# Chosen keys and values projected head by head over column groups, the keys turned by one transpose

## The chip, the cores and the metric

One core of a Trainium2 chip runs the whole program. The metric is device time in microseconds: the median of three executions of the kernel before is 1634.5 us (1634.48 to 1635.63). The core has TensorE (PE; its weight loads are listed apart as PEld), VectorE (DVE), ScalarE (ACT), GpSimd (POOL) and the queue of SyncE (SP), which issues the DMAs here.

## What is computed

x is 8 batches of 512 tokens by 128 features. The program is a feed-forward block, an attention block and the feed-forward block again, each added to x. The attention has 16 heads and three branches that share the queries; the middle one, over 32 chosen tokens, is what the change is about:

```
scores = (x @ w_imp)[..., 0]
_, idx = jax.lax.top_k(scores, KEEP)            # KEEP = 32
idx = jnp.sort(idx, axis=1)
sel = jnp.take_along_axis(x, idx[:, :, None], axis=1)
ks = (sel @ w_selk).reshape(B, KEEP, N_HEAD, NOPE + ROPE_D)   # 32 + 64 features a head
vs = (sel @ w_selv).reshape(B, KEEP, N_HEAD, V_HEAD)          # 32 features a head
ks = concat([ks[..., :NOPE], rope(ks[..., NOPE:], cos, sin)])
a1 = attn(q, k1, v1, causal); a2 = attn(q, ks, vs); a3 = attn(q, kw, vw, causal)
out = (gate_0 * a1 + gate_1 * a2 + gate_2 * a3) @ w_proj
```

Everything is float32, but for the causal mask.

## The kernel before

**Iterations and slots.** An iteration (`it`) is one batch and one group of four heads (`g`, 0 to 3), so there are 32. Each is cut into 20 slots (`n`). In a slot PE does the slot's extra units (`extras`), one step of the causal scores (`score_step`, L596 to L604), and the transposes of the probabilities of four slots earlier (`transpose_step`, L617). DVE takes the row maxima (L1263, L1268), ACT the exponentials (L791), POOL scales the probabilities by the inverse sums (`normalise_step`, L980), and DVE and ACT in turn move the transposed ones out of PSUM (L1282, L806). The weighted values (L628) run in two bursts, in slots 6 and 16. Every engine runs its list in the order written; semaphores join them. The next batch is prepared beside this (`make`, numbers s = 20 g + n), the last feed-forward block also (`finish`); the last four iterations have nothing to prepare.

**Banks.** Units outside the scores share two PSUM banks in turn: `SEQ` is their order, and `begin` makes unit i wait until unit i-2 has been read (`read_by`). `REGULAR` says which unit stands in which slot.

**The chosen tokens.** Once a batch, in the iteration with g = 3, DVE ranks the chosen tokens, PE turns the row of codes into columns (unit `codes`, L554, slot 14), DVE makes one-hot matrices with the 32 columns repeated four times (L1196), PE gathers the tokens with them (unit `gather`, L561, slot 16), and ACT copies them to `selb`, features by 4 x 32 tokens (L849).
In slot 17 of each iteration PE projects them for the next one (unit `kv`, `chosen_projections`): three matmuls give the keys by feature, 128 rows (four heads by 32) by 32 tokens (L650), and one gives the values by token (L652):

```
for j in range(3):
    pe.matmul(o[:, j * KEEP:(j + 1) * KEEP], wcs_s[:, j * 128:(j + 1) * 128], selb[:, 0:KEEP], ...)
ended(pe.matmul(o[:, 128:256], selb[:], wcs_s[:, 384:512], ...), "kv")
```

DVE then forms four rotary products (L1226 to L1235), copies the unrotated third to `s_out` (L1243) and writes the gated block-diagonal values `vbd` (L1244). POOL adds the products in slot 18 (L948, L950). SP spreads `s_out` to `ksh`, where each head's 96 features lie on 96 partitions, with twelve copies of 4 KB (`chosen_heads`, called from `mid`). In slot 6 of the next iteration PE takes the chosen scores from it (unit `s2t`, L639): four matmuls, one a head, each into its own 32 rows of the bank, as the weighted values of L628 also are.

**SP's order.** `mid` spreads queries and first keys for the next iteration, loads wq, does `chosen_heads`, loads wcs; `head` then waits for the window keys of the next iteration, spreads them and loads the other weights.

Of the kernel before, what the change touches and what calls it, by code (L numbers as in the profile page):

```python
# [8 lines left out]
ALU = mybir.AluOpType  # L9
ACT = mybir.ActivationFunctionType  # L10
# [57 lines left out]
def moved_by(n):  # L68
# [4 lines left out]
CUT = 11  # L73
REGULAR = {0: [("kw_x1", 0)], 1: [("kw_x2", 0)], 2: [("kw_n", 0)], 4: [("v1", 0)], 6: [("s2t", 0)], 7: [("out", -1), ("vw", 0)],
           8: [("s2", 0)], 9: [("q_x1", 1)], 10: [("q_n", 1)], 11: [("q_x2", 1)], 12: [("p2t", 0)], 13: [("k1_n", 1)],
# [49 lines left out]
def macaron_kernel(nc, x, wr_t, wk_t, wv_t, mu_r, mu_k, w_lat, w_gate, w_imp, g_q, g_kv,  # L125
                   wc, wq, wl, wp, ident_c, mask_c, block_c, iota_c, cosk_c, sink_c,
                   coskr_c, sinkr_c, out):
    with ExitStack() as ctx:
# [29 lines left out]
        def shared(rows, width, stage):  # L158
# [9 lines left out]
        block_m = sb("block_m", [128, 128])  # L168
        iota = sb("iota", [128, 128])
        wlat_s = sb("wlat_s", [128, LAT])  # L170
        cosk, sink = (sb(n, [128, T]) for n in ("cosk", "sink"))
# [35 lines left out]
        ckb = sb("ckb", [KVL + ROPE, T])  # L207
        selb = sb("selb", [128, 128])
        gb = sb("gb", [128, 3])
# [3 lines left out]
        w_out = shared(128, 3 * T, "heads")  # L213
        s_out = sb("s_out", [128, 3 * KEEP])
        k_out = sb("k_out", [128, T])
# [26 lines left out]
                                          "rank", "code", "codel", "onehot", "selb")}  # L242
        s_xz = sem("s_xz")
        s_zero, s_gb, s_ident, s_ffn, s_scaled = (sem(n) for n in ("s_zero", "s_gb", "s_ident", "s_ffn", "s_scaled"))
# [23 lines left out]
                   "kw_n": (s_kwn, 1, 1), "vw": (s_vw, 1, 1), "s2t": (s_s2t, 1, 1), "s2": (s_d2, 1, 1),  # L268
                   "p2t": (s_p2t, 1, 1),
                   "out": (s_x2, 1, 2), "a_xt": (M["xt"], 1, 1), "a_k": (M["kr"], 1, 1), "a_r": (M["sig"], 1, 1),  # L270
# [16 lines left out]
        def unit_done(now, name, d=0):  # L287
# [8 lines left out]
        late = [(cosk[:], cosk_c), (sink[:], sink_c), (iota[:], iota_c), (block_m[:], block_c),  # L296
                (m_latn[:, 0:128], mask_c)]
        N_FFN = 16 * len(ffn_weights)
        N_CONST = 16 * (len(consts) + 1)
# [20 lines left out]
        def _(sp):  # L320
# [61 lines left out]

            def chosen_heads(it):
                sp.wait_ge(s_ksn, it + 1)
                sp.wait_ge(s_adds, 2 * it + 2)
                for j in range(3):
                    spread(ksh, s_out[:, j * KEEP:(j + 1) * KEEP], 32 * j, KEEP, s_ksh)

            def window_heads(it):
# [8 lines left out]
            load_wcw(0)  # L398
            load_wp(0)
            load_x(1, s_xin)  # L400
            load_nqb(0)
# [4 lines left out]
            load_wq(1)  # L406
            chosen_heads(0)
            sp.wait_ge(*unit_done(NOW0, "kv"))
            load_wcs(1)

            def mid(now):
                new = now.made is not None and now.g == G - 1
                next_heads(now.it + 1, (now.g + 1) % 2, now.it * NS + NS // 2, now.made if new else None)
                end = now.made is None and now.g == G - 2
                if not end:
                    load_wq((now.g + 2) % G)
                sp.wait_ge(*unit_done(now, "s2t"))
                chosen_heads(now.it + 1)
                if not end:
                    load_wcs((now.g + 2) % G)  # L420

# [43 lines left out]
            for loaded, count in ((s_wq, ITERS), (s_wl, ITERS), (s_wcs, ITERS), (s_wcw, ITERS), (s_wp, ITERS),  # L465
                                  (s_nqb, B), (s_ckb, B), (s_xtb, B), (s_krope, B * HG),
                                  (s_qh, 3 * HG * ITERS), (s_k1h, HG * ITERS), (s_ksh, 3 * HG * ITERS),
                                  (s_kwh, 3 * HG * ITERS)):
                sp.wait_ge(loaded, 16 * count)

        @block.tensor
        def _(pe):
# [31 lines left out]
            def make(now, name):  # L504
# [29 lines left out]
                elif name == "imp":  # L534
                    ended(pe.matmul(begin(now, name)[0:1, :], wimp_s[:], m_xt2[:], start=True, stop=True), name)
                elif name == "tr_q":
                    pe.wait_ge(M["latn"], 2 * c + 1)
                    o = begin(now, name)
                    for n in range(NT):
                        m = pe.transpose(o[0:QL, n * 128:(n + 1) * 128], m_latn[:, n * LAT:n * LAT + QL], ident[:])  # L540
                    ended(m, name)
                elif name == "tr_k":
                    pe.wait_ge(M["latn"], 2 * c + 2)
                    pe.wait_ge(M["krope"], 2 * c + 2)
                    o = begin(now, name)
                    for n in range(NT):
                        m = pe.transpose(o[0:KVL + ROPE, n * 128:(n + 1) * 128],
                                         m_latn[:, n * LAT + QL:(n + 1) * LAT], ident[:])
                    ended(m, name)
                elif name == "codes":  # L550
                    pe.wait_ge(M["code"], c + 1)
                    o = begin(now, name)
                    for n in range(NT):
                        m = pe.matmul(o[:, n:n + 1], m_kr[0:1, n * 128:(n + 1) * 128], ident[0:1, 0:1],  # L554
                                      start=True, stop=True)
                    ended(m, name)
                elif name == "gather":
                    pe.wait_ge(M["onehot"], c + 1)
                    o = begin(now, name)
                    for n in range(NT):  # L560
                        m = pe.matmul(o[:, 0:128], m_xn2[:, n * 128:(n + 1) * 128], m_xk[:, n * 128:(n + 1) * 128],  # L561
                                      start=(n == 0), stop=(n == NT - 1))
                    ended(m, name)
# [70 lines left out]
            def chosen_scores(now):  # L634
                pe.wait_ge(s_ksh, 16 * 3 * HG * (now.it + 1))
                qh = qh2[now.g % 2]
                o = begin(now, "s2t")
                for h in range(HG):
                    m = pe.matmul(o[h * KEEP:(h + 1) * KEEP, :], ksh[:, h * KEEP:(h + 1) * KEEP],  # L639
                                  qh[:, h * T:(h + 1) * T], start=True, stop=True)  # L640
                ended(m, "s2t")

            def chosen_projections(now, d):
# [4 lines left out]
                o = begin(now, "kv", d)  # L648
                for j in range(3):
                    pe.matmul(o[:, j * KEEP:(j + 1) * KEEP], wcs_s[:, j * 128:(j + 1) * 128], selb[:, 0:KEEP],  # L650
                              start=True, stop=True)
                ended(pe.matmul(o[:, 128:256], selb[:], wcs_s[:, 384:512], start=True, stop=True), "kv")  # L652

# [8 lines left out]
            def extras(now, n):  # L662
# [8 lines left out]
                if n == 2:  # L671
                    window_features(now, "kw_n")
                if n == 4:
                    if now.first:
# [103 lines left out]
        def _(act):  # L778
# [31 lines left out]
            def make(now, s):  # L810
# [36 lines left out]
                if s == 76:  # L847
                    act.wait_ge(*unit_done(now, "gather"))
                    act.activation(selb[:], bank_of(now, "gather")[:, 0:128], ACT.Copy).then_inc(M["selb"], 1)  # L849

# [19 lines left out]
            def extras(now, n):  # L870
                it = now.it
                if n == 2:
                    take(now, "kw_n", w_out[:, 0:T], s_kwn)
                if n == PV_OLD:
                    take(now, "s2t", p2t[:], s_s2t)
# [65 lines left out]
        def _(pool):  # L941
# [18 lines left out]
            def rotate_chosen(it):  # L960
                if it:
                    pool.wait_ge(s_ksh, 16 * 3 * HG * it)
                pool.wait_ge(s_ropes, it + 1)
                for half in range(2):
                    rotate(half, rope_s, s_out, KEEP, s_adds)

# [80 lines left out]
        def _(dve):  # L1047
# [56 lines left out]
            def make(now, s):  # L1104
# [88 lines left out]
                if s == 75:  # L1193
                    dve.wait_ge(M["codel"], c + 1)
                    for n in range(NT):
                        m = dve.tensor_scalar(m_xk[:, n * 128:(n + 1) * 128], iota[:], m_code[:, n:n + 1], None,  # L1196
                                              ALU.is_equal)
# [38 lines left out]

            def chosen_keys_and_values(now, d, first=False):
                first_products(now, "kv", d, rope_s, KEEP, KEEP)
                second_products(now, "kv", d, rope_s, KEEP, 2 * KEEP, s_ropes)
                if not first:  # L1240
                    dve.wait_ge(s_ksh, 16 * 3 * HG * (now.it + d))
                o = bank_of(now, "kv", d)
                dve.tensor_copy(s_out[:, 0:KEEP], o[:, 0:KEEP]).then_inc(s_ksn, 1)  # L1243
                dve.scalar_tensor_tensor(out=vbd[:], in0=o[:, 128:256], scalar=gb[:, 1:2], in1=block_m[:],  # L1244
                                         op0=ALU.mult, op1=ALU.mult).then_inc(s_vbd, 1)
# [139 lines left out]
            dve.wait_ge(s_gb, 1)  # L1385
            chosen_keys_and_values(NOW0, 0, first=True)
            slots(NOW0, range(CUT))
# [73 lines left out]
```

## Time and profile before

| | |
|---|---|
| median of 3 executions | 1634.5 us |
| the profiled execution's own time | 1633.06 us |
| its span, first to last instruction | 1631.3 us |
| PE busy | 1576.5 us (97%) |
| POOL busy | 1337.4 us (82%) |
| DVE busy | 1247.8 us (76%) |
| ACT busy | 972.2 us (60%) |
| mean granted clock of TensorE, share of full | 0.982 |

Busy time is what the engine spent on instructions, with the overlap of matmuls in flight modelled, so a busy PE is not a full one. A float32 matmul shows as two passes, a transpose as one; the distance between starts of passes, not their length, is what PE's time is made of. Times in the rows are microseconds from the start of the span. The steady part repeats every four iterations.

### The profile page before, as it was taken

Reading aid. Unit: us, or ns where it says so; the run is one execution under the profiler, and the core shown is the slowest. Engines: PE = TensorE matmul, PEld = TensorE weight load, DVE = VectorE, ACT = ScalarE, POOL = GpSimd, SP = SyncE. Lnnn points to the kernel's source line nnn. Section 1 sums busy time; section 2 is a strip of 40 time slices with the busy share of each in tenths; the row PEclk is TensorE's granted clock in tenths of the full one; section 3 lists DMA queues with packets and bytes.
Section 4 is the critical chain, followed back from the end, with each engine's and each line's share of the span. In section 5 each row is a group of like instructions: output and inputs, shape, how many; then the busy total and the mean of one; then the engine's idle time right before and its main releaser. Section 6 shows DMA issues by size and latency. Waiting matters only on the chain.

```text
span 1631.3 us, 31465 instructions
## 1 busy us (share of the span) xinstructions
PE 1576.5 (97%) x10038; PEld 1030.6 (63%) x10038; DVE 1247.8 (76%) x3435; ACT 972.2 (60%) x2936; POOL 1337.4 (82%) x1257
## 2 busy tenths in 40 slices
PE   4999999999999999999999999999999999999995
PEld 2556666666666666666666666666666666666663
DVE  4678787788778787778868878778877879777763
ACT  2456565666557565566566666566556666556662
POOL 1588898888888898887988889888888889888883
PEclk7799999999999999999999999999999999999997
DMA  2421222221321222221221222221232221222220
GB/s 74 118 52 47 62 79 63 60 54 43 95 61 49 60 55 80 58 63 47 77 72 51 53 58 73 74 60 47 51 93 55 57 60 45 82 66 75 66 56 7
DMA packets 96963, 101.90 MB, mean 62 GB/s; under 512 B 37408, under 2 KB 55072, under 8 KB 96800
## 3 DMA queue, kind: packets, MB, share of 16 engines
q1 hardware_dynamic: 95248, 98.93, 23.0%
q8 instruction: 83, 1.36, 0.3%
q10 hardware_dynamic: 1552, 0.95, 0.2%
q14 instruction: 80, 0.66, 0.1%
HBM read 27.95 MB, written 2.10 MB: 18 GB/s over the span
## 4 chain that ended last, share of the span: by engine, by line
PE 75%; DVE 16%; POOL 6%; issue 2%; ACT 1%; DMA 1%; SPq 1%; POOLq 0%; DVEq 0%; ACTq 0%
PE bank L596 26%; PE bank L617 13%; PE bank L502 9%; PE bank L628 8%; PE bank L498 7%; POOL probs L980 4%; DVE negmax L1268 3%; PE bank L601 2%; DVE probs_t L1282 2%; PE bank L639 2%; DVE negmax L1263 1%; PE bank L712 1%; PE bank L492 1%; PE bank L650 1%; DVE p L1253 1%
## 5 line engine op out<-in xcount | busy, mean ns | idle before, releaser
L980 POOL TENSOR_SCALAR probs<-probs,linv 128x256 f32<-128x256 f32 (+3 forms) x1024 | 1122.2, 1108 | 221.9 <-DVE linv L1291 218.3
L791 ACT ACTIVATE probs<-bank,negmax 128x256 f32<-128x256 f32 (+3 forms) x1024 | 534.5, 527 | 518.6 <-DVE negmax L1268 399.9
L596 PE MATMUL bank<-heads 96*128 96x128 f32 (+3 forms) x2048 | 667.0, 438 | 0.0
L1268 DVE TENSOR_REDUCE negmax<-bank 128x1 f32<-128x128 f32 (+2 forms) x768 | 367.2, 505 | 152.8 <-PE bank L604 95.6
L596 PEld LDWEIGHTS bank<-heads 96*128 96x128 f32 x2048 | 319.9, 191 | 160.4 <-issue 133.2
L617 PEld LDWEIGHTS bank<-ident,probs 128*128 128x128 f32 x2560 | 288.6, 141 | 169.6 <-issue 135.8
L617 PE MATMUL bank<-ident,probs 128*128 128x128 f32 x2560 | 385.7, 273 | 6.5 <-ACT probs_t L806 3.9
L791 ACT ACTIVATION_READ_ACCUMULATOR probs<-bank,negmax 128x1 f32 x1024 | 203.5, 199 | 0.0
L1282 DVE COPY probs_t<-bank 128x512 f32<-128x512 f32 (+2 forms) x384 | 179.6, 495 | 1.8 <-PE bank L617 1.8
L806 ACT ACTIVATE probs_t<-bank 128x128 f32<-128x128 f32 (+2 forms) x384 | 159.7, 454 | 1.8 <-PE bank L617 1.8
L1263 DVE TENSOR_REDUCE negmax<-bank 128x2 f32<-128x512 f32 x128 | 87.9, 686 | 52.1 <-PE bank L601 50.0
L601 PE MATMUL bank<-mask_b,ident_b 128*128 128x256 bf16 x384 | 105.4, 275 | 0.0
L1291 DVE RECIPROCAL linv<-lsum 128x2 f32<-128x2 f32 (+1 forms) x640 | 97.8, 153 | 2.0 <-ACT probs L791 1.9
L502 PE MATMUL bank<-xtb,wcw_s 128*128 128x512 f32 x192 | 99.3, 599 | 0.0
L502 PE MATMUL bank<-nqb,wq_s 96*128 96x512 f32 x186 | 95.8, 596 | 1.5 <-DVE p L1253 1.5
L948 POOL TENSOR_TENSOR heads<-heads 128x512 f32<-128x512 f32 x64 | 81.6, 1276 | 8.8 <-DVE heads L1235 8.8
L950 POOL TENSOR_TENSOR heads<-heads 128x512 f32<-128x512 f32 x64 | 87.4, 1366 | 0.0
L628 PE MATMUL bank<-probs_t,vw 128*32 128x512 f32 (+3 forms) x1024 | 76.9, 442 | 0.8 <-DVE probs_t L1282 0.8
L628 PE MATMUL bank<-probs_t,v 128*32 128x512 f32 (+3 forms) x1024 | 75.6, 436 | 0.0
L781 ACT ACTIVATE p2t<-bank 128x512 f32<-128x512 f32 x64 | 38.0, 593 | 44.7 <-PE bank L639 44.7
L604 PEld LDWEIGHTS bank<-mask_b,ident_b 128*128 128x128 bf16 x256 | 24.8, 97 | 61.8 <-issue 61.8
L601 PEld LDWEIGHTS bank<-mask_b,ident_b 128*128 128x128 bf16 x384 | 37.7, 98 | 37.5 <-issue 0.6
(164 smaller groups left out, 1883.6 us busy)
## 6 DMA issues: line engine op xcount, KB each, us to landing
heads<-heads SPq DMA_DIRECT2D x768, 64.0 KB, 2.0
wcs_s<-in_wc SPq DMA_DIRECT2D x32, 256.0 KB, 3.0
wcw_s<-in_wc SPq DMA_DIRECT2D x32, 256.0 KB, 2.7
heads<-k_out SPq DMA_DIRECT2D x128, 64.0 KB, 2.0
ksh<-s_out SPq DMA_DIRECT2D x384, 4.0 KB, 1.7
wq_s<-in_wq SPq DMA_DIRECT2D x32, 144.0 KB, 2.4
heads<-m_ck SPq DMA_DIRECT2D x32, 128.0 KB, 2.1
x_all<-in_x SPq DMA_DIRECT2D x8, 256.0 KB, 4.5
```

The source lines that it names most:

```text
L498: m = pe.matmul(o[:, n * 128:(n + 1) * 128], src[:, n * 128:(n + 1) * 128], w, start=True, stop=True)
L502: ended(pe.matmul(begin(now, name, d)[:], w, src, start=True, stop=True), name)
L596: pe.matmul(o[:, at:at + w], qh[:, h * T + qt * 128:h * T + w], (k1h, kwh)[a][:, h * T:h * T + w], start=(at == 0), stop=False)
L601: m = pe.matmul(blocks[:, ends[0]:ends[1] + 1:ends[1] - ends[0], :], ident_b[:], mask_b[:, None, :].broadcast_to([128, 2, 128]), start=Fal ...
L617: m = pe.transpose(o[:, k * 128:(k + 1) * 128], probs[:, p + k * 128:p + (k + 1) * 128], ident[:])
L628: m = pe.matmul(o_bank[32 * h:32 * h + 32, k * 128:T], v[:, k * 128 + 32 * h:k * 128 + 32 * h + 32], keys_of(a, h, k), start=False, stop=( ...
L791: m = act.activation(probs[:, p + at:p + at + w], s_bank[S_BANK[n]][:, at:at + w], ACT.Exp, bias=negmax[:, r:r + 1], accum_out=lsum[:, i:i ...
L806: m = act.activation(place(a, h, 1, qt)[:, 0], src[:, at:at + w].rearrange("p (k q) -> p k q", q=128), ACT.Copy)
L980: m = pool.tensor_scalar(cols, cols, linv[:, i + j:i + j + 1], None, ALU.mult)
L1263: m = dve.tensor_reduce(negmax[:, r:r + NT + 1:NT], src[:].rearrange("p (j k) -> p j k", j=2), axis=AX.X, op=ALU.max, negate=True)
L1268: m = dve.tensor_reduce(negmax[:, r:r + 1], src[:, at:at + w], axis=AX.X, op=ALU.max, negate=True)
L1282: m = dve.tensor_copy(place(a, h, 1, qt)[:, 0], src[:, at:at + w].rearrange("p (k q) -> p k q", q=128))
```

## The change

Each of the four heads gets a matmul of its own in `kv`: 32 tokens, which are now the stationary side, by its 128 features (96 of the key, 32 of the value), written to its 32 rows of the bank. So keys and values come by token. The rotation is done by token, with two products over 64 columns and a table `turn` that is made once at the start out of eight small loads. The keys are turned to features by one transpose of 128 x 96 (new unit `kst`, slot 3 of the next iteration), which ACT copies to `ksh`; the twelve copies of SP are gone, and SP's waits around them. `selb`, the one-hot matrices and the gather are 32 columns wide instead of 128, and `codes` uses transposes instead of matmuls.

```diff
--- before.py
+++ after.py
...
-REGULAR = {0: [("kw_x1", 0)], 1: [("kw_x2", 0)], 2: [("kw_n", 0)], 4: [("v1", 0)], 6: [("s2t", 0)], 7: [("out", -1), ("vw", 0)],
+REGULAR = {0: [("kw_x1", 0)], 1: [("kw_x2", 0)], 2: [("kw_n", 0)], 3: [("kst", 0)], 4: [("v1", 0)], 6: [("s2t", 0)], 7: [("out", -1), ("vw", 0)],
...
+        turn_r = sb("turn_r", [128, 2 * HALF])
+        turn = sb("turn", [128, 2 * 2 * HALF])
...
-        selb = sb("selb", [128, 128])
+        selb = sb("selb", [128, KEEP])
-        s_out = sb("s_out", [128, 3 * KEEP])
+        s_out = sb("s_out", [128, DK])
...
-                   "p2t": (s_p2t, 1, 1),
+                   "p2t": (s_p2t, 1, 1), "kst": (s_ksh, 1, 1),
...
+        turns = [(turn_r[32 * h:32 * h + 32, j * HALF:(j + 1) * HALF], t[0:KEEP, 0:HALF])
+                 for h in range(HG) for j, t in enumerate((coskr_c, sinkr_c))]
...
-            def chosen_heads(it):
-                sp.wait_ge(s_ksn, it + 1)
-                sp.wait_ge(s_adds, 2 * it + 2)
-                for j in range(3):
-                    spread(ksh, s_out[:, j * KEEP:(j + 1) * KEEP], 32 * j, KEEP, s_ksh)
...
+            for dst, src in turns:
+                sp.dma_start(dst, src).then_inc(s_turnl, 16)
...
             load_wq(1)
-            chosen_heads(0)
             sp.wait_ge(*unit_done(NOW0, "kv"))
...
                     load_wq((now.g + 2) % G)
-                sp.wait_ge(*unit_done(now, "s2t"))
-                chosen_heads(now.it + 1)
                 if not end:
+                    sp.wait_ge(*unit_done(now, "kv", 1))
                     load_wcs((now.g + 2) % G)
...
-                        m = pe.matmul(o[:, n:n + 1], m_kr[0:1, n * 128:(n + 1) * 128], ident[0:1, 0:1],
-                                      start=True, stop=True)
+                        m = pe.transpose(o[:, n:n + 1], m_kr[0:1, n * 128:(n + 1) * 128], ident[0:1, 0:1])
-                        m = pe.matmul(o[:, 0:128], m_xn2[:, n * 128:(n + 1) * 128], m_xk[:, n * 128:(n + 1) * 128],
+                        m = pe.matmul(o[:, 0:KEEP], m_xn2[:, n * 128:(n + 1) * 128], m_xk[:, n * KEEP:(n + 1) * KEEP],
...
-                pe.wait_ge(s_ksh, 16 * 3 * HG * (now.it + 1))
+                pe.wait_ge(s_ksh, now.it + 1)
...
-                for j in range(3):
-                    pe.matmul(o[:, j * KEEP:(j + 1) * KEEP], wcs_s[:, j * 128:(j + 1) * 128], selb[:, 0:KEEP],
-                              start=True, stop=True)
-                ended(pe.matmul(o[:, 128:256], selb[:], wcs_s[:, 384:512], start=True, stop=True), "kv")
+                weights = wcs_s[:].rearrange("p (j c) -> p j c", j=4)
+                for h in range(HG):
+                    m = pe.matmul(o[32 * h:32 * h + 32, 0:128], selb[:], weights[:, :, 32 * h:32 * h + 32],
+                                  start=True, stop=True)
+                ended(m, "kv")
+            def chosen_keys_turned(now):
+                pe.wait_ge(s_ksn, now.it + 1)
+                pe.wait_ge(s_adds, 2 * now.it + 2)
+                ended(pe.transpose(begin(now, "kst")[0:DK, 0:128], s_out[:], ident[:]), "kst")
...
+                if n == 3:
+                    chosen_keys_turned(now)
...
-                    act.activation(selb[:], bank_of(now, "gather")[:, 0:128], ACT.Copy).then_inc(M["selb"], 1)
+                    act.activation(selb[:], bank_of(now, "gather")[:, 0:KEEP], ACT.Copy).then_inc(M["selb"], 1)
...
+                if n == 3:
+                    act.wait_ge(*unit_done(now, "kst"))
+                    act.activation(ksh[:], bank_of(now, "kst")[0:DK, 0:128], ACT.Copy).then_inc(s_ksh, 1)
...
-                if it:
-                    pool.wait_ge(s_ksh, 16 * 3 * HG * it)
-                for half in range(2):
-                    rotate(half, rope_s, s_out, KEEP, s_adds)
+                x1c, x2s, x1s, x2c = (rope_s[:, j * HALF:(j + 1) * HALF] for j in range(4))
+                pool.tensor_tensor(s_out[:, NOPE:NOPE + HALF], x1c, x2s, ALU.subtract).then_inc(s_adds, 1)
+                pool.tensor_tensor(s_out[:, NOPE + HALF:DK], x1s, x2c, ALU.add).then_inc(s_adds, 1)
...
-                        m = dve.tensor_scalar(m_xk[:, n * 128:(n + 1) * 128], iota[:], m_code[:, n:n + 1], None,
+                        m = dve.tensor_scalar(m_xk[:, n * KEEP:(n + 1) * KEEP], iota[:, 0:KEEP], m_code[:, n:n + 1], None,
...
-            def chosen_keys_and_values(now, d, first=False):
-                first_products(now, "kv", d, rope_s, KEEP, KEEP)
-                second_products(now, "kv", d, rope_s, KEEP, 2 * KEEP, s_ropes)
-                if not first:
-                    dve.wait_ge(s_ksh, 16 * 3 * HG * (now.it + d))
+            def chosen_keys_and_values(now, d):
+                dve.wait_ge(*unit_done(now, "kv", d))
-                dve.tensor_copy(s_out[:, 0:KEEP], o[:, 0:KEEP]).then_inc(s_ksn, 1)
-                dve.scalar_tensor_tensor(out=vbd[:], in0=o[:, 128:256], scalar=gb[:, 1:2], in1=block_m[:],
+                for j in range(2):
+                    m = dve.tensor_tensor(rope_s[:, j * 64:(j + 1) * 64], o[:, NOPE:DK], turn[:, j * 64:(j + 1) * 64],
+                                          ALU.mult)
+                m.then_inc(s_ropes, 1)
+                dve.tensor_copy(s_out[:, 0:NOPE], o[:, 0:NOPE]).then_inc(s_ksn, 1)
+                values = o[:, None, DK:DK + VH].broadcast_to([128, HG, VH])
+                dve.scalar_tensor_tensor(out=vbd[:].rearrange("p (j d) -> p j d", j=HG), in0=values,
+                                         scalar=gb[:, 1:2], in1=block_m[:].rearrange("p (j d) -> p j d", j=HG),
...
-            chosen_keys_and_values(NOW0, 0, first=True)
+            dve.wait_ge(s_turnl, 16 * len(turns))
+            for at, src in ((0, turn_r[:]), (2 * HALF, turn_r[:, HALF:2 * HALF]), (3 * HALF, turn_r[:, 0:HALF])):
+                m = dve.tensor_scalar(turn[:, at:at + src.shape[1]], src, float(H), None, ALU.mult)
+            m.then_inc(s_turn, 1)
+            dve.wait_ge(s_turn, 1)
+            chosen_keys_and_values(NOW0, 0)
```

PE, slot 17 (the unit `kv` between the transposes of slot 16 and the scores of slot 17), before:

```order
L604 MATMUL bank<-mask_b,ident_b 128x128
L617 MATMUL bank<-ident,probs 128x128 x4
L650 MATMUL bank<-selb,wcs_s 128x32 x3
L652 MATMUL bank<-wcs_s,selb 128x128
L596 MATMUL bank<-heads 128x256 x2
```

and with the change:

```order
L601 MATMUL bank<-mask_b,ident_b 128x128
L614 MATMUL bank<-ident,probs 128x128 x4
L648 MATMUL bank<-wcs_s,selb 32x128 x4
L593 MATMUL bank<-heads 128x256 x2
L598 MATMUL bank<-mask_b,ident_b 128x2x128
```

The place is the same: three matmuls of 32 columns and one of 128 have become four of 128 columns that fill 32 rows each.

PE, slots 2 to 4 of the next iteration, before:

```order
L502 MATMUL bank<-xtb,wcw_s 128x512
L596 MATMUL bank<-heads 128x256 x2
L601 MATMUL bank<-mask_b,ident_b 128x2x128
L617 MATMUL bank<-ident,probs 128x128 x4
L596 MATMUL bank<-heads 128x512
L604 MATMUL bank<-mask_b,ident_b 128x128
L617 MATMUL bank<-ident,probs 128x128 x4
L498 MATMUL bank<-wl_s,ckb 128x128 x4
```

and with the change:

```order
L500 MATMUL bank<-xtb,wcw_s 128x512
L593 MATMUL bank<-heads 128x256 x2
L598 MATMUL bank<-mask_b,ident_b 128x2x128
L614 MATMUL bank<-ident,probs 128x128 x4
L656 MATMUL bank<-ident,s_out 96x128
L593 MATMUL bank<-heads 128x512
L601 MATMUL bank<-mask_b,ident_b 128x128
```

The new transpose stands ahead of the scores of slot 3. As it takes a bank in the turn of the two, it waits for the second rotary product of the window keys (unit `kw_x2`), the values of slot 4 (unit `v1`, L498) now wait for ACT's copy of `kw_n`, and `s2t` waits for ACT's copy to `ksh`.

SP, one `mid` and the spreading after it, before:

```order
L361 DMA heads<-heads 32x512 x4
L361 DMA heads<-k_out 32x512 x4
L361 DMA heads<-heads 32x512 x8
L333 DMA wq_s<-in_wq 96x384
L361 DMA ksh<-s_out 32x32 x12
L339 DMA wcs_s<-in_wc 128x512
L361 DMA heads<-heads 32x512 x12
```

and with the change:

```order
L365 DMA heads<-heads 32x512 x4
L365 DMA heads<-k_out 32x512 x4
L365 DMA heads<-heads 32x512 x8
L337 DMA wq_s<-in_wq 96x384
L343 DMA wcs_s<-in_wc 128x512
L365 DMA heads<-heads 32x512 x12
```

Twelve issues are gone from between the loads of wq and wcs; the rest keeps its order.

## Rows read from the trace of the kernel before

**Rows 1.** Waits of PE: line and releaser, total us, times, longest.

```profile
PE bank L617 <- ACT probs_t L806: 3.9, 15, 0.7
```

**Rows 2.** Chain of waits, 800 to 1030 us: start, us, what.

```profile
820.52 1.05 PE bank L554 x8
...
854.66 0.69 DVE negmax L1263
...
877.99 0.09 DVE rope_s L1226
...
887.95 0.63 PE bank L617 x4
...
1014.96 1.05 PE bank L554 x8
```

**Rows 3.** Timeline of PE around kv of g = 3: start, us, what.

```profile
829.93 0.27 PE L617 MATMUL bank<-ident,probs 128*128 128x128 f32 x1
830.04 0.75 PE L650 MATMUL bank<-selb,wcs_s 128*128 128x32 f32 x6
...
830.93 0.38 PE L596 MATMUL bank<-heads 96*128 96x256 f32 x1
```

**Rows 4.** Timeline of PE, way into L628 in slot 16, and its last part.

```profile
825.19 0.27 PE L617 MATMUL bank<-ident,probs 128*128 128x128 f32 x1
825.39 0.64 PE L628 MATMUL bank<-probs_t,v 128*32 128x512 f32 x4
...
827.35 0.40 PE L628 MATMUL bank<-probs_t,v 128*32 128x128 f32 x8
827.68 0.38 PE L561 MATMUL bank<-m_xk,m_xn 128*128 128x128 f32 x1
```

**Rows 5.** Chain, g = 0: units of 512 columns without and with column tiles.

```profile
835.29 0.86 PE bank L502 x2
...
849.45 0.86 PE bank L639 x8
```

**Rows 6.** Chain: four transposes of 128 x 128.

```profile
100.59 0.44 PE bank L492 x4
```

**Rows 7.** Chain, start: DVE's products of 128 columns.

```profile
33.83 0.80 DVE m_kr L1160 x4
```

**Rows 8.** Timeline of SP, iteration 1: the twelve copies to ksh.

```profile
105.28 7.78 SPq L361 DMA_DIRECT2D ksh<-s_out x12
```

**Rows 9.** Timeline of all engines, slots 2 to 4 of g = 1.

```profile
886.85 0.67 DVE L1235 TENSOR_TENSOR heads<-bank,cosk 128x512 f32<-128x512 f32 x1
...
888.42 1.02 PE L596 MATMUL bank<-heads 96*128 96x512 f32 x2
...
888.83 0.59 ACT L781 ACTIVATE heads<-bank 128x512 f32<-128x512 f32 x1
...
889.78 0.28 PE L498 MATMUL bank<-wl_s,ckb 96*128 96x128 f32 x1
```

**Rows 10.** Timelines of ACT and PE, slots 3 to 5 of g = 3.

```profile
992.21 0.22 ACT L791 ACTIVATION_READ_ACCUMULATOR probs<-bank,negmax 128x1 f32 x1
...
992.76 0.71 PE L596 MATMUL bank<-heads 96*128 96x128 f32 x3
```

**Rows 11.** Timelines of POOL and PE, slots 17 and 18 of g = 2.

```profile
975.80 1.67 POOL L943 TENSOR_TENSOR m_rms<-m_ms,power 128x8 f32<-128x8 f32 x1
...
978.04 1.74 POOL L980 TENSOR_SCALAR probs<-probs,linv 128x384 f32<-128x384 f32 x1
...
980.01 0.49 PE L617 MATMUL bank<-ident,probs 128*128 128x128 f32 x3
```

**Rows 12.** Start: timelines of SP and PE, and issues to landing (median us).

```profile
53.58 0.59 SPq L361 DMA_DIRECT2D heads<-heads  x1
...
56.38 1.27 PE L596 MATMUL bank<-heads 96*128 96x128 f32 x3
...
heads<-heads SPq DMA_DIRECT2D x768, 64.0 KB, 2.0
```

More of the change, by code:

```diff
@@ L242, in macaron_kernel @@
                                           "rank", "code", "codel", "onehot", "selb")}
-        s_xz = sem("s_xz")
+        s_xz, s_turn, s_turnl = (sem(n) for n in ("s_xz", "s_turn", "s_turnl"))
         s_zero, s_gb, s_ident, s_ffn, s_scaled = (sem(n) for n in ("s_zero", "s_gb", "s_ident", "s_ffn", "s_scaled"))
@@ L466, in _ @@
                                   (s_nqb, B), (s_ckb, B), (s_xtb, B), (s_krope, B * HG),
-                                  (s_qh, 3 * HG * ITERS), (s_k1h, HG * ITERS), (s_ksh, 3 * HG * ITERS),
+                                  (s_qh, 3 * HG * ITERS), (s_k1h, HG * ITERS),
                                   (s_kwh, 3 * HG * ITERS)):
```

## The prediction

> **What bounds the kernel now.** I began with the waits of PE: the longest stand in the start and the end, the third is 3.9 us in fifteen waits for ACT [rows 1], and none of the 18 rows names a DMA. So PE, 97% busy, runs from one matmul to the next, and its time is the sum of the distances between the starts of passes. A pass that vanishes is worth its distance where PE is what others wait for, and where that is, the chain of waits tells. A round of four iterations, from codes to codes, is 194.44 us. In it the chain runs along PE to 854.66, leaves to DVE there, goes over POOL and over DVE's products for the chosen keys at 877.99, and is back on PE only at 887.95 [rows 2]. That stretch begins in slot 7 of g = 0 and ends in slot 2 of g = 1, so it holds the `kv` unit of g = 0. Behind it the chain stays with PE to the next codes, but for DVE's work in slots 7 to 14 of g = 3.
>
> **The `kv` unit on PE.** From the last transpose ahead (829.93) to the first score behind (830.93) it takes 1.00 us: six passes of 32 columns, 0.10 apart although 32 columns are short, and two of 128 [rows 3]. The new unit has eight passes of 128 columns, each head in its own 32 rows. The nearest row is the last part of L628, of the same shape: eight such passes take 827.35 to 827.68, 0.33 us with the way out; the way in, from a transpose to the first pass, takes 0.20 [rows 4]. So 0.53 in place of 1.00: **-0.47 us**. That four heads share the time is seen at L639 too, whose eight passes of 512 columns cost 0.86, as much as the two of one L502 [rows 5]. Upper bound: if the passes came one by one at 0.11, it would be 0.20 + 7 x 0.11 + 0.20 = 1.17, a loss of 0.17. A smaller doubt is that each head reads its weights in four pieces of 32 columns, which no row shows; at twice the distance it would be 0.20 + 2 x 0.33 = 0.86. I take full speed, as the row nearest in shape has it.
>
> One rule speaks against the change. The rows show that going into or out of column tiles costs 0.20 from start to start where 0.11 is usual [rows 3, 4], so 0.18 a visit, and this is in the 0.53. The Trainium skill, TensorEngine Tiling (Array Packing), section Key Properties, says that a change of the tiling mode drains TensorE. Taken as a full emptying, an estimate with the 0.27 us that a transpose lasts in these rows, each switch would cost 0.16 more than the usual distance, 0.14 a visit beyond what the rows give, some 4 us in all, and the sum would be -6 where the rows make it -10.3. Rows and rule agree that a switch costs; the rows have the smaller price, and I go by them.
>
> **The new transpose.** Four transposes cost 0.44 [rows 6], so one adds **+0.11** an iteration. It lies on PE's path everywhere, in g = 1 too (slot 3 follows 887.95).
>
> **Codes and gather.** The eight passes of the codes take 1.05 [rows 2]; as four transposes they save four distances of 0.11, **-0.45** a batch, on the chain; bounds -0.2 and -0.6. The gather keeps eight passes, and fewer columns leave the 0.10 of [rows 3]: nothing.
>
> **DVE.** Four products of 32 columns, 0.09 to 0.10 each [rows 2], become two of 64. Products of 128 columns take 0.20 each [rows 7]; in between I take 0.13, so **-0.13** an iteration, bounds 0 and -0.2. Copy and values stay. This counts only in g = 0, where the chain passes. The narrower one-hots lie beside PE's work: nothing.
>
> **POOL, SP, ACT.** POOL's two sums keep their size. SP loses twelve issues, 7.78 us [rows 8]; PE waits for no DMA, so nothing follows. ACT gets a copy of 128 columns in slot 3, ahead of that slot's exponential; 512 columns take 0.59 [rows 9], so some 0.2 us. In g = 3 this exponential ends at 992.43, and PE takes the bank at 992.76 [rows 10]: 0.33 of room, and 0.11 by which PE comes later. It fits, barely.
>
> **New waits.** The transpose waits for DVE's second window product; in g = 1, the tightest, that ends at 887.52, and PE comes to slot 3 at 888.42. Then `v1` waits for ACT's `kw_n`, done at 889.42, and PE is there at 889.78 [rows 9]. Both have room. If PE did wait there, the scores and transposes of slots 3 and 4 are queued behind it, and DVE's maxima wait for these.
>
> **What is kept.** Per round: `kv` of g = 1 and g = 3 in full, -0.94. `kv` of g = 0 lies off the chain; DVE gives -0.13. In g = 2 POOL is close: it works without a gap from 975.80 on, its scaling ends at 978.04 + 1.74 = 979.78, and PE takes that up at 980.01 [rows 11]. Less the hand-over, about 0.1, PE gains 0.15 there and not 0.47. Codes -0.45, four transposes +0.44. Sum -0.94 - 0.13 - 0.15 - 0.45 + 0.44 = -1.23; seven rounds, **-8.6**. The last four iterations prepare nothing: three `kv` and four transposes, -1.41 + 0.44, **-1.0** (other end 0). At the start codes and `kv` are shorter too, but the first scores, at 56.38, need the last copy of queries, issued at 53.58 and landing 2.0 later [rows 12]: at most 0.8 sooner, taken as **-0.75** (other end 0). The eight loads and the table of `turn` lie in idle time of SP and DVE there. Total -10.3. The profiled execution took 1633.06, so 1622.7; the median of the runs is 1.4 above it: 1624.
>
> **The rivals.** (a) *All of PE's saving passes*: POOL in g = 2 and the stretch over DVE in g = 0 yield as well. Then 31 x (0.47 - 0.11) + 7 x 0.45 + 0.75 = 15.1, giving 1619.4. For it: those chains begin at events of PE that move forward too. Against it: POOL's work of [rows 11] begins before this `kv` is done.
> (b) *The hand-over of the keys stops PE.* DVE, POOL, PE, ACT and PE again now work in a row, and the turn of the two banks is tighter by one unit. From 0.31 us of new waiting an iteration nothing is left: about 1634; at 0.2 it is 1630. Against it the room in [rows 9, 10], for it that 0.33 is little.
> (c) *Slower: the four heads don't share the time.* The place is `kv`; it decides from a length of about 1.0 us, where the codes alone pay the transposes. At 1.17 each iteration costs 0.28 more, 31 x 0.28 - 7 x 0.45 = +5.5: 1640. [rows 5] speaks against it; for it only that the pieces of 32 columns are new.
> (d) *`kv` doesn't get shorter*, as the loads of weights bind it and not the columns: 31 x 0.11 - 3.15, within 1 us of no change, 1634. [rows 4] is against it.
>
> **How the numbers follow.** Forecast 0.62, (a) 0.17, (b) 0.12, (c) 0.05, (d) 0.04. The range takes in the forecast with its bounds (pieces at twice the distance cost 0.33 in the seventeen places that count, 5 to 6 us: 1630), (a) with cheaper codes, 1617, and the lighter half of (b), 1630.5; 0.15 to 0.2 is left out. A measurement here tells 0.2%, 3.3 us, from no change. Faster by more: the forecast, (a) and half of (b), 0.85. Within it: (d) and most of the other half of (b), 0.09. Slower: (c) and the rest of (b), 0.06.
>
> **What would show it.** In the new profile: 0.53 us from the last transpose to the first score around `kv`, its passes starting four together; one pass for `kst` without idle time ahead; four passes of codes in about 0.5; PE idle on POOL for some 0.3 in slot 18 of g = 2; rounds of 193.2. I am wrong if `kv` takes 0.8 or more, if PE waits ahead of the new transpose, `v1` or `s2t`, or if a round shrinks by less than 0.5.

## The result, and the profile after

The changed kernel takes 1631.1 us (median of 11 executions, 1628.3 to 1632.8), the kernel before 1635.6 beside it (11, 1634.2 to 1636.8): a ratio of 0.9971, 95% interval 0.9963 to 0.9979. That is 4.5 us less where 10.3 were forecast, and outside the range (1617 to 1630.5) on its slow side. The profiled execution took 1631.37 us, its span is 1629.6.

The work repeats every four iterations, so a first table shows where the steady part moved: the distance from the first pass of `kw_x1` in one iteration to that in the next, median over the steady rounds, against what the prediction's own terms give for it.

| iteration with | before | after | moved | forecast |
|---|---|---|---|---|
| g = 0 | 46.13 | 46.21 | +0.08 | -0.02 |
| g = 1 | 50.95 | 51.43 | **+0.48** | -0.36 |
| g = 2 | 50.11 | 49.88 | -0.23 | -0.04 |
| g = 3 | 47.25 | 46.38 | -0.87 | -0.81 |
| round | 194.44 | 193.90 | -0.54 | -1.23 |

Seven rounds give -3.8, the three last steps -0.23 each, and the start nothing that lasts; that is the 4.5. (The two profiled spans themselves lie only 1.7 apart, as iteration 1 begins 2.2 later in the profile after; experiment 7 looks at that.) One iteration of four went the wrong way.

The waits of PE in the profile after (line and releaser, total us, times, longest), the ones that answer to [rows 1] and one that has no counterpart there:

```profile
PE bank L496 <- ACT ksh L882: 6.6, 7, 0.9
PE bank L614 <- ACT probs_t L812: 3.2, 10, 0.7
PE bank L614 <- ACT probs_t L808: 2.0, 6, 0.3
```

The first line is new: seven times, once a round, PE waits 0.94 us at L496 for ACT's copy of the turned keys. The unit is `a_r`, which prepares the next batch in slot 4 of g = 1. The timeline of PE there (start, us, what, and in brackets the idle time ahead and its releaser):

```profile
888.60 0.27 PE L656 MATMUL bank<-ident,s_out 128*96 128x128 f32 x1
888.71 1.02 PE L593 MATMUL bank<-heads 96*128 96x512 f32 x2
...
890.07 1.06 PE L496 MATMUL bank<-wl_s,ckb 96*128 96x128 f32 x8
892.07 1.13 PE L496 MATMUL bank<-wr_s,m_xr 128*128 128x128 f32 x8 [0.94 <-ACT ksh L882]
```

The new transpose (L656) costs its 0.11 with no idle time, and so does not stop PE; nor does `v1` (890.07). But `a_r` is two places behind the transpose in the turn of the two banks, so it can't begin before ACT has emptied the transpose's bank. The chain of waits (start, us, what) shows why ACT is late there:

```profile
878.39 0.25 DVE rope_s L1250 x2
...
889.62 0.62 DVE negmax L1275
890.30 0.34 issue
890.63 0.65 ACT probs L797 x3
891.28 0.49 ACT probs_t L812
891.77 0.16 ACT ksh L882
891.93 0.14 issue
892.07 1.02 PE bank L496 x7
```

Before, the chain left DVE for PE in slot 2, at 887.95 [rows 2]. Now it stays on DVE up to the maxima of slot 3, passes through ACT, whose copy of the keys stands behind an exponential and an eviction, and comes to PE only in slot 4.

Around `kv` of g = 3, against [rows 3] (timeline of PE, start, us):

```profile
830.58 0.27 PE L614 MATMUL bank<-ident,probs 128*128 128x128 f32 x1
830.78 0.32 PE L648 MATMUL bank<-wcs_s,selb 128*32 128x128 f32 x4
830.91 0.29 PE L648 MATMUL bank<-wcs_s,selb 128*32 128x128 f32 x4
831.13 0.48 PE L593 MATMUL bank<-heads 96*128 96x256 f32 x1
831.45 0.38 PE L593 MATMUL bank<-heads 96*128 96x256 f32 x1
```

From the last transpose to the first score it is 0.56 where 1.00 stood before, and four heads do start together, twice. But the second score starts 0.32 behind the first, which was 0.22 before: 0.10 of the gain is given back right behind the unit. The kernel before has the same step behind its own unit in column tiles (a matmul in column tiles fills 32 rows of its bank, so four stand side by side), the chosen scores of [rows 5]. Timeline of PE, before:

```profile
850.24 0.70 PE L596 MATMUL bank<-heads 96*128 96x512 f32 x1
850.77 0.59 PE L596 MATMUL bank<-heads 96*128 96x512 f32 x1
851.20 0.22 PE L604 MATMUL bank<-mask_b,ident_b 128*128 128x128 bf16 x1
```

The first pass of 512 columns takes 0.53 to the next start, the second 0.43.

The codes, against the eight passes of [rows 2] (timeline of PE):

```profile
821.81 0.40 PE L552 MATMUL bank<-ident,m_kr 1*128 1x1 f32 x4
822.15 0.38 PE L593 MATMUL bank<-heads 96*128 96x128 f32 x1
```

The next unit starts 0.34 behind the first pass; before it was 0.98 (820.52 to 821.50). So 0.64 is saved, not 0.45: the four transposes of one column stand 0.06 to 0.09 apart.

### The profile page after: what moved, and what is told of

The parts are those of the page before. It is cut to its first block, busy times and chain, and to the rows that moved or that the text cites. A ratio compares the mean times of both kernels' runs of the same rounds, so it can differ in the third digit from the quotient of the medians.

```text
span 1629.6 us, 31029 instructions
## 1 busy us (share of the span) xinstructions
PE 1565.3 (96%) x10038; PEld 1006.4 (62%) x10038; DVE 1246.5 (76%) x3374; ACT 976.0 (60%) x2968; POOL 1332.7 (82%) x1257
## 4 chain that ended last, share of the span: by engine, by line
PE 72%; DVE 18%; POOL 6%; issue 2%; ACT 1%; DMA 1%; SPq 0%; POOLq 0%; DVEq 0%; ACTq 0%
PE bank L593 26%; PE bank L614 12%; PE bank L500 9%; PE bank L625 8%; PE bank L496 7%; POOL probs L989 5%; DVE negmax L1280 3%; PE bank L598 2%; DVE probs_t L1294 2%; DVE negmax L1275 2%; PE bank L636 2%; PE bank L718 1%; PE bank L490 1%; DVE p L1265 1%; PE bank L526 1%
```

## Experiments

All times stand beside runs of the kernel before on the same chip (1635.4 to 1635.7 us). Iterations are told apart as in the table above.

**1. The transpose two slots later.** `kst` on PE and its copy on ACT go to the end of slot 5, in g = 1 behind `a_k`, the next batch's unit there; the two calls move with the place in `SEQ`.

```diff
-REGULAR = {0: [("kw_x1", 0)], 1: [("kw_x2", 0)], 2: [("kw_n", 0)], 3: [("kst", 0)], 4: [("v1", 0)], 6: [("s2t", 0)], 7: [("out", -1), ("vw", 0)],
+REGULAR = {0: [("kw_x1", 0)], 1: [("kw_x2", 0)], 2: [("kw_n", 0)], 4: [("v1", 0)], 6: [("s2t", 0)], 7: [("out", -1), ("vw", 0)],
...
+KST_AT = 5
...
+            if n == KST_AT and it < ITERS:
+                seq.append(("kst", it))
```

> The changed kernel with the transpose of the chosen keys and its copy moved from slot 3 to the end of slot 5, behind the unit a_k; nothing else. Theory A (the new stop in g = 1 is the bank hand-over: a_r stands two units behind kst and waits for ACT's late copy of the keys): that wait of 0.9 us a time goes, the iteration of g = 1 falls from 51.43 to about 50.5, a round from 193.90 to about 193.0, and the time from 1631.1 to 1624 to 1626. Rival B (ACT itself is what is late in slots 3 to 5 of g = 1, and whoever comes next waits for it): PE waits as long at another unit of slots 4 to 6, a round stays within 0.2 of 193.9, 1630 to 1632.

It took 1625.4 us, ratio 0.9937 (0.9925 to 0.9949). g = 1 fell from 51.43 to 50.51, a round to 193.2. The timeline of PE at the same place:

```profile
883.05 1.06 PE L499 MATMUL bank<-wl_s,ckb 96*128 96x128 f32 x8
883.95 1.06 PE L499 MATMUL bank<-wr_s,m_xr 128*128 128x128 f32 x8
884.84 1.03 PE L596 MATMUL bank<-heads 96*128 96x128 f32 x4
```

`v1` and `a_r` follow on each other without a gap. Theory A holds: a wait of 0.94 us in one slot of four iterations was worth 5.7 us, and the sum of the forecast had missed by 5.8. The chain has changed too:

```profile
870.81 0.61 DVE negmax L1283
...
872.22 0.49 ACT probs_t L811
872.71 0.14 issue
872.85 0.63 PE bank L617 x4
```

It leaves DVE at the end of g = 0, ahead of DVE's products for the chosen keys, and from there runs on PE. In this run PE also waits for POOL's scaling, five of the six times in g = 2, 0.17 each, where the prediction had some 0.3:

```profile
PE bank L617 <- POOL probs L992: 1.5, 6, 0.7
```

In five of its seven rounds g = 2 takes 50.09 and in two 49.88. Other profiles fall on the one or the other too (the changed kernel 49.88 in six of seven, the kernel with the codes put back 50.10 in all). In these three profiles the rounds at 50.08 to 50.10 are the ones in which PE waits that 0.17 for POOL; what decides between the two levels was not found.

**2. The copy later on ACT.** Run 1 moved PE's unit and ACT's copy, so the copy's place ahead of an exponential could have been what cost the time.

```diff
-                if n == 3:
-                    act.wait_ge(*unit_done(now, "kst"))
-                    act.activation(ksh[:], bank_of(now, "kst")[0:DK, 0:128], ACT.Copy).then_inc(s_ksh, 1)
...
                     extras(now, n)
                     exp_step(now, n)
+                    if n == 3:
+                        act.wait_ge(*unit_done(now, "kst"))
+                        act.activation(ksh[:], bank_of(now, "kst")[0:DK, 0:128], ACT.Copy).then_inc(s_ksh, 1)
```

> The changed kernel with ACT's copy of the turned keys moved from in front of slot 3's exponential to behind it; PE's order and banks as in the change. The run with the transpose in slot 5 moved this copy too, so it left open whether the bank or the copy's place on ACT cost the time. Theory A (a_r waits for the bank that this copy empties): the exponential of slot 3 in g = 1 is one of 512 columns, about 0.68 from its start to the next, so a_r's stop grows from 0.94 to about 1.6, g = 1 goes from 51.43 to 51.9 to 52.1, 1634 to 1636. Rival B (what costs is the copy that delays the exponential by 0.16 in each slot 3): g = 1 gets shorter or stays, 1628 to 1631.

It took 1659.0 us, ratio 1.0143 (1.0127 to 1.0158): the direction of theory A, and far more than its size. The timeline of PE at that place in g = 1, and in the g = 2 behind it:

```profile
906.03 1.06 PE L496 MATMUL bank<-wl_s,ckb 96*128 96x128 f32 x8
908.88 1.59 PE L496 MATMUL bank<-wr_s,m_xr 128*128 128x128 f32 x8 [1.79 <-ACT ksh L909]
...
962.16 1.16 PE L496 MATMUL bank<-wl_s,ckb 96*128 96x128 f32 x8 [1.31 <-ACT ksh L909]
```

The stretches of PE in g = 1 (from:to, us, busy and instructions, granted clock, share of DMA, GB/s):

```profile
907.00:909.00 2.00, 0.21 (x2) 1.00 0.43 106
909.00:910.00 1.00, 1.00 (x7) 0.70 0.02 4
910.00:911.00 1.00, 1.00 (x6) 0.50 0.00 0
911.00:912.00 1.00, 1.00 (x3) 0.50 0.09 25
912.00:913.00 1.00, 1.00 (x7) 0.60 0.00 0
```

The stop of `a_r` grew by 0.85, where about 0.66 was expected. Behind it the granted clock was at half (1.2 of 2.4 GHz) for some 3.4 us (0.70 and 0.60 are the stretches in which it falls and rises); the iteration grew by 2.52, so the clock took the other 1.7: from `a_r` to the next unit PE needs 4.05 us where it needed 2.38. This comes in all seven rounds. And in g = 2, where `c_v`, a unit of the last feed-forward block, stands between the transpose and `v1`, `v1` itself is now stopped for 1.31 us (L496 at 962.16), with the clock at full behind it, and that iteration takes 51.47. Neither the half clock nor the stop of `v1` was in the expectation. Rival B is out.

**3. One visit to column tiles less.** `weighted_values(0)`, itself in column tiles, moves from slot 16 to slot 17, straight ahead of `kv`.

```diff
-PV_OLD, PV_NEW = 6, 16
+PV_OLD, PV_NEW = 6, 17
```

> The changed kernel with the weighted values of the window's first half moved from slot 16 to slot 17, straight ahead of kv, so that PE goes into column tiles and out of them once for both. Theory A (a visit to column tiles costs 0.09 on the way in and 0.19 at the way out and in the first scores behind): up to 0.2 us an iteration less than what the move itself does to the kernel before (next run), in all 3 to 6 us, and kv's passes start 0.11 behind the last pass of the weighted values. Rival B (the scores behind kv are longer for another reason): the passes in front and behind keep 0.20 and 1.0, no gain against the control.

It took 1624.5 us, ratio 0.9931 (0.9918 to 0.9945), 6.6 less than the changed kernel and more than theory A's 3 to 6. g = 1 and g = 3 each lost 0.33, not 0.2, and so did the last iterations with g = 0 and g = 2. The timeline of PE:

```profile
826.91 0.62 PE L625 MATMUL bank<-probs_t,v 128*32 128x256 f32 x12
827.34 0.40 PE L648 MATMUL bank<-wcs_s,selb 128*32 128x128 f32 x8
827.67 0.48 PE L593 MATMUL bank<-heads 96*128 96x256 f32 x1
```

`kv` follows 0.09 behind the last pass of the weighted values. The control is the same edit in the kernel before, where `kv` is no tiled unit:

> Control for the run before it: the kernel before with the weighted values of slot 16 moved to slot 17 in the same way, where kv is no column-tiled unit. Theory A: no visit is saved here, within 2 us of 1635.6, plus or minus what the two slots' balance makes. Rival B: the same gain or loss as in the changed kernel.

It took 1636.2 us, ratio 1.0007 (0.9999 to 1.0016); g = 1, g = 3 and the last iterations stayed within 0.01. In g = 2 of the steady rounds the control took 0.45 more (PE waits 0.28 there for DVE's `m_latn`), so the move is not free there, and the price is read from the iterations that the control left alone. So a visit costs 0.33 us and not the 0.18 that the prediction read from the switches alone: 0.11 on the way in, 0.09 on the way out, 0.10 in the first scores behind, and the little rest within the passes.

The Trainium skill, TensorEngine Tiling (Array Packing), section Key Properties, says that a change of tiling mode drains TensorE. The trace agrees that a switch costs. The prediction's estimate by that rule, 0.32 a visit, comes near the 0.33 in its sum but not in its parts: it had 0.16 at each switch, where the trace has 0.11, 0.09 and a further 0.10 in the matmul behind. The prediction went by the smaller figure of the rows, which had left that matmul out.

**4. Both edits together.**

> The changed kernel with both edits of the first runs together: the keys' transpose behind a_k in slot 5, and the weighted values of slot 16 in slot 17 ahead of kv. Theory A (the stop at a_r and the second visit to column tiles are separate costs on PE's path): the two gains add, 0.80 and 0.42 a round, so a round of about 192.8 and 1618 to 1620. Rival B (with both gone another engine bounds g = 1 and g = 2, as POOL already stops PE for 0.1 to 0.7 us there when only the first is gone): less than two thirds of the second gain is left, 1621.5 or more.

It took 1617.4 us, ratio 0.9885 (0.9869 to 0.9902), with 50.18 in g = 1 and 46.04 in g = 3. The gains add, and a little more (a round of 192.3, where theory A had 192.8 and 1618 to 1620), and this version beats both kernels: 18 us below the kernel before, 13.7 below the change as it was made.

**5. The codes alone, put back and put in.** First the changed kernel with the codes as matmuls:

```diff
-                        m = pe.transpose(o[:, n:n + 1], m_kr[0:1, n * 128:(n + 1) * 128], ident[0:1, 0:1])
+                        m = pe.matmul(o[:, n:n + 1], m_kr[0:1, n * 128:(n + 1) * 128], ident[0:1, 0:1],
+                                      start=True, stop=True)
```

> The changed kernel with the eight-pass matmuls of the codes put back in place of the four transposes; the rest, the narrower gather too, stays changed. Theory A (the codes are wholly on PE's path in g = 3 and are worth 0.64 us a batch, as the shift of the steps behind them in the trace shows, more than the 0.45 forecast): g = 3 goes from 46.38 to about 47.0, 1635 to 1636.5, which is no gain over the kernel before. Rival B (part of the 0.64 is from the gather and from less waiting that the other edits gave): at most 0.45 comes back, 1633 to 1634.5.

It took 1635.5 us, ratio 1.000 (0.999 to 1.001), g = 3 47.03: without the codes the whole change is worth nothing. Then the opposite edit alone in the kernel before:

> The kernel before with the codes' matmuls alone replaced by transposes. Theory A: g = 3 falls from 47.26 to about 46.6, 1630 to 1632, so that this edit alone gives as much as the whole change. Rival B: the gain is 0.45 or less a batch, or is taken back in the next iteration, 1632.5 or more.

It took 1630.6 us, ratio 0.9966 (0.9954 to 0.9978), g = 3 46.61. One line of the change gives as much as all of it.

**6. The rest without the stop.** Run 1 with the codes as matmuls, to see whether the new `kv` is worth anything by itself.

> The changed kernel with the transpose of the keys in slot 5 and the codes as the eight-pass matmuls of before: the head-by-head kv and the turned keys without the stop and without the codes' part. Theory A (stop, codes and kv are separate and add): the sum of what was measured, 1625.4 plus the 4.4 to 5 of the codes, 1629.5 to 1631, a round of about 193.8. Rival B (kv by itself is worth nothing, as the run with the codes put back and the stop kept came out level with the kernel before): 1634 to 1636.

It took 1628.0 us, ratio 0.9953 (0.9939 to 0.9967), a round of 193.7. Rival B falls: the new `kv` with its transpose is worth some 7 us, all of which the stop took away. The sum was not exact, and the time lies below theory A's range: the codes add 2.6 to run 1 and not 4.4 or more, as g = 2 takes 49.90 here in five of seven rounds and 50.09 in run 1. That this comes of the codes is not shown: with the stop kept it is the other way round, 49.88 with the transposes and 50.10 with the matmuls.

**7. The start.** In the profile after, iteration 1 began at 105.86, in the one before at 103.64. The last copy of the queries was issued at 54.49, where [rows 12] have 53.58, so the first scores began at 56.56 and not 0.8 sooner; PE, done earlier with codes and `kv`, stood idle for 1.87 us ahead of them, and the granted clock was at half up to 62.8 instead of 57.6. Two matmuls of 512 columns fill the idle time:

```diff
+                    if now.first and n == 0:
+                        for _ in range(2):
+                            pe.matmul(s_bank[0][:], wcw_s[:, 128:256], xtb[:], start=True, stop=True)
```

> The changed kernel with two matmuls of 512 columns more on PE, once, at the start, ahead of the first scores, where PE stands idle for 1.87 us waiting for the last copies of the queries; their results are overwritten by the scores. Theory A (the idle stretch is why the granted clock stays at half up to 62.8 instead of 57.6, and this ate the start's gain): the first scores start at about 56.5 as before, the clock rises at 57 to 59, the start is 2 to 3 us shorter, 1628 to 1629. Rival B (when the clock rises there has nothing to do with the idle stretch): no difference, 1630.5 to 1631.5.

The clock was full from 56.4 on and iteration 1 began at 102.67, but the time is 1630.3 us (1626.2 to 1632.2), ratio 0.9969 (0.9955 to 0.9982), which does not differ from the changed kernel. And the changed kernel once more:

> The changed kernel once more, for a second profile of its start. Theory A (in which stretches of the start the clock is granted in full differs from run to run, so the later loop start of the first profile, 3.3 us behind where the forecast wants it, is mostly not of the change): the second iteration's first unit starts between 102.5 and 104.5 instead of at 105.86. Rival B (the changed start is what keeps the clock low): it starts at 105.5 to 106.5 again, with the full clock from 62 to 63.

This one execution took 1630.7 us; its iteration 1 began at 103.14 and its first scores at 55.92. The stretches of PE in the two profiles of the same kernel (us, busy, instructions, granted clock), first the one shown so far:

```profile
20.00:30.00 10.00, 3.49 (x12) 1.00 0.00 1
55.00:58.00 3.00, 1.44 (x4) 0.50 0.62 180
58.00:61.00 3.00, 3.00 (x5) 0.50 0.00 0
61.00:64.00 3.00, 3.00 (x8) 0.70 0.02 5
```

and the second:

```profile
20.00:30.00 10.00, 4.40 (x15) 0.52 0.00 1
55.00:58.00 3.00, 2.42 (x6) 0.50 0.45 139
58.00:61.00 3.00, 3.00 (x6) 0.62 0.00 0
61.00:64.00 3.00, 3.00 (x14) 1.00 0.02 5
```

The full stretches lie elsewhere in the same program. Over the profiles with the old `kv` iteration 1 begins at 103.05 to 104.30, over those with the new one and no filler at 102.44 to 105.86. So the first profile's late start is mostly scatter, and the 0.75 forecast can't be seen in it. Whether the idle time costs a part stays open: with the filler the clock rose as expected, but what that gained is less than these runs can tell.

## Why the prediction missed

- **"New waits": the step that failed.** It asked whether the transpose or `v1` would stop PE in g = 1 and found room for both; both had it. A unit put into the turn of two banks also makes the unit two places behind it wait for the new unit's reader, and in g = 1 that is not `s2t`, as the description of the change has it, but `a_r`, a unit of the next batch's preparation two slots sooner. It waited 0.94 us a round, a term that the sum has at nothing. The rows shown of the change's order ended ahead of it. Rival (b), the hand-over of the keys, had named the tighter turn of the banks and even the price: 0.2 us an iteration gives 1630, and 0.94 once in four iterations is 0.23. But its place was not looked for beyond the regular units. Runs 1 and 2 show it. The signs of being wrong missed it too: `kv` takes 0.56, PE waits neither ahead of the transpose nor of `v1` or `s2t`, and a round shrank by 0.54, just over the 0.5 named.
- **`kv`, -0.47: mis-sized.** The block itself was 0.56 (0.53 forecast), at the full rate that [rows 4] promised, so rivals (c) and (d) are out. But 0.10 comes back in the scores behind, and the net is 0.35. With the transpose that leaves 0.24 an iteration, and the last iterations moved by 0.23 each, -0.7 in all where -1.0 was forecast.
- **The transpose, +0.11:** as forecast.
- **Codes, -0.45: too small.** On the chain in full, as argued, but 0.64; even the bound of -0.6 fell short. **The gather, nothing:** its first pass takes 0.08 less and the first pass of the scores behind it 0.08 more; net nothing. So a slower first pass of scores is not a mark of column tiles alone: in run 3, where transposes and no tiled unit stand ahead of the narrowed gather, it is there too (0.51 to the next start instead of 0.43).
- **DVE in g = 0, -0.13.** The two products take 0.25 on the chain for the 0.39 of the four, so the size is right, but the path was not. The iteration still grew by 0.08: PE gains the 0.35 of `kv`, pays 0.11 for the transpose, and then waits 0.33 for an eviction of ACT (L808). ACT's work there hangs on maxima that DVE takes ahead of these products, as the chain of run 1 shows.
- **SP and ACT.** The twelve copies of [rows 8] are gone and nothing followed; in g = 3, where ACT's copy had 0.33 of room [rows 10], the gain came in full.
- **POOL's limit in g = 2** showed in some rounds and not in others, worth -0.02 with it (50.09) and -0.23 without (49.88); forecast -0.04.
- **The start, -0.75:** not found, within a scatter of some 3 us; the first scores began 0.18 later in one profile and 0.46 sooner in the other.
- **The round.** Without the stop (run 1) the four iterations moved by +0.08, -0.44, -0.02 and -0.87, in all -1.25 where -1.23 was forecast. That sum agrees partly by luck, as errors cancel: g = 1 gained 0.20 more than `kv` and the transpose give, as a wait of 0.19 that PE had there for ACT (L806, among [rows 1]) is gone; the codes gave more, g = 0 and `kv` less.

## What to carry to other kernels

When a unit is put into a ring of buffers, list for every iteration the unit that comes one ring length behind it, units of other stages included, and ask when the new unit's reader will be done; the new unit and its reader may have room while that one has none. The cost of a change of tiling is read up to the second matmul behind it, and tiled units are worth putting side by side. And an edit of several parts should be timed part by part: here one line gave the whole gain, and one slot number hid the rest.

## What was unexpected of the hardware

- A visit to column tiles, between float32 transposes and full-width scores, costs 0.33 us at the full clock, a third of it in the first full-width matmul behind.
- Transposes of a single column stand 0.06 apart, passes of a float32 matmul of one column 0.11.
- Stops of PE of 0.94 and 1.31 us left the granted clock at full, one of 1.79 us was followed by half clock for 3.4 us in each of seven rounds, which cost twice what the 0.85 us of longer waiting itself did.
- The same program had its full-clock stretches of the start at different places in two runs, and iteration 1 began 2.7 us apart.
